# A four-layer attention whose value and output weight matrices are multiplied together ahead of use

## The edit

The product of the value and the output weights of a layer (`fold`, 256 by 256) is made by four bfloat16 matmuls of 256 columns, and the value bias times the output weights by four of one column; the host hands the value weights over transposed. The product is split into a high and a low part, and the value projection takes three matmuls in place of two. What the value blocks give is then the next layer's input itself, so `project_out` with its splits is gone, in the last layer too. The fold of layer i+1 stands at step j = 4 of layer i; that of layer 0 stands ahead of the first projection. The two value blocks of the first half move behind the last scores; the last turn stands in the middle of the second of them. The next layer's key and query projections of the first half stand between the two value blocks of the second half, and its value projection behind them.

```diff
-def three_parts(pe_out, nc, w_hi, w_lo, m_hi, m_lo, chunks, last_inc=None):
+def three_parts(pe_out, nc, w_hi, w_lo, m_hi, m_lo, chunks, opens=True, closes=True):
 
     n = 3 * len(chunks)
     i = 0
     for k in chunks:
         for w, m in ((w_hi, m_hi), (w_hi, m_lo), (w_lo, m_hi)):
-            last = nc.tensor.matmul(pe_out, w(k), m(k), start=(i == 0), stop=(i == n - 1))
+            last = nc.tensor.matmul(pe_out, w(k), m(k), start=(opens and i == 0), stop=(closes and i == n - 1))
             i += 1
     return last
...
-        self.w = chip.sb("b_w", [P, 4, NC, D], F32R, ctx)
-        self.w_in, self.wo_in, self.b_in, self.w_ready, self.order_sem = (
-            chip.sem("b_" + s) for s in ("win", "woin", "bin", "wok", "sord"))
-
...
-    def load_qkv(self, sp, i):
-        for n in range(3):
+        self.w = chip.sb("b_w", [P, 2, NC, D], F32R, ctx)
+        self.w_in, self.vo_in, self.b_in, self.w_ready = (chip.sem("b_" + s) for s in ("win", "voin", "bin", "wok"))
+
+    def load_qk(self, sp, i):
+        for n in range(2):
             sp.dma_start(self.raw[:, n], self.matrices[n][i].rearrange("(k p) n -> p k n", p=P))\
                 .then_inc(self.w_in, 16)
 
-    def load_o(self, sp, i):
-        sp.dma_start(self.raw[:, 3], self.matrices[3][i].rearrange("(k p) n -> p k n", p=P)).then_inc(self.wo_in, 16)
+    def load_vo(self, sp, i):
+        for n in range(2, 4):
+            sp.dma_start(self.raw[:, n], self.matrices[n][i].rearrange("(k p) n -> p k n", p=P))\
+                .then_inc(self.vo_in, 16)
 
     def load(self, sp):
...
+        self.load_vo(sp, 0)
 
     def split(self, pool):
-        pool.wait_ge(self.w_in, 48)
-        for m in (1, 0, 2):
-            if m == 0:
-                op = self.nc.gpsimd.tensor_scalar(self.w[:, m], self.raw[:, m], self.SCALE, None, ALU.mult)
-            else:
-                op = self.nc.gpsimd.tensor_copy(self.w[:, m], self.raw[:, m])
-            op.then_inc(self.w_ready, 1)
+        pool.wait_ge(self.w_in, 32)
+        self.nc.gpsimd.tensor_copy(self.w[:, 1], self.raw[:, 1]).then_inc(self.w_ready, 1)
...
 
         K_FIRST = [(0, 1, 0, 0, FIRST), (1, 1, 1, 0, FIRST + 1)]
-        Q_FIRST = [(2, 0, 0, 0, FIRST), (3, 0, 1, 0, FIRST + 1)]
+        Q_FIRST = [(2, 0, 0, 0, SECOND), (3, 0, 1, 0, SECOND + 1)]
...
-                sp.wait_ge(w_ready, i * 3 + 3)
-                weights.load_qkv(sp, i + 1)
-                sp.wait_ge(wo_ready, i + 1)
-                weights.load_o(sp, i + 1)
+                sp.wait_ge(w_ready, i * 2 + 2)
+                weights.load_qk(sp, i + 1)
+                sp.wait_ge(vo_mm, i + 1)
+                weights.load_vo(sp, i + 1)
 
         @block.tensor
         def _(pe):
...
 
+            def fold(i):
+
+                pe.wait_ge(vo_in, i * 32 + 32)
+                pe.wait_ge(bv_ready, i + 1)
+                for m in range(NC):
+                    for k in range(NC):
+                        nc.tensor.matmul(ps[:, O_BANK, m * D:(m + 1) * D], w_raw[:, 2, k, m * P:(m + 1) * P],
+                                         w_raw[:, 3, k, :], start=(k == 0), stop=(k == NC - 1))
+                for c in range(NC):
+                    for k in range(NC):
+                        last = nc.tensor.matmul(ps[:, O_BANK + 1, c:c + 1], w_raw[:, 3, k, c * P:(c + 1) * P],
+                                                bv[:, k:k + 1], start=(k == 0), stop=(k == NC - 1))
+                last.then_inc(vo_mm, 1)
+
             def project_v(half):
 
                 for bank in range(2):
                     for u in range(2):
                         rows = slice((half * 4 + bank * 2 + u) * P, (half * 4 + bank * 2 + u + 1) * P)
                         last = two_parts(ps[:, T_BANK + bank, u * D:(u + 1) * D],
-                                         [x[:, k, rows] for k in range(NC) for x in (chip.h_hi, chip.h_lo)],
-                                         [w[:, 2, 0, :], w[:, 2, 0, :], w[:, 2, 1, :], w[:, 2, 1, :]])
+                                         [x[:, k, rows] for k in range(NC) for x in (chip.h_hi, chip.h_hi, chip.h_lo)],
+                                         [x[:, k, :] for k in range(NC) for x in (vo_hi, vo_lo, vo_hi)])
                     last.then_inc(v_mm, 1)
 
             def layer(i, last_layer):
...
 
-                def values(half, c):
+                def values(half, c, first=0, last=NJ):
+
+                    chunks = range(first, last)
                     pe.wait_ge(t_lo, i * NJ + 4 * (half + 1))
+                    if half:
+                        pe.wait_ge(o_lo, i * OB + (2 + c))
+                    elif last_layer:
+                        pe.wait_ge(vo_lo_done, LAST * 2 + 2)
+                    else:
+                        pe.wait_ge(vo_lo_done, i * 2 + 4)
                     cc = slice(c * P, (c + 1) * P)
-                    three_parts(ps[:, O_BANK + c, :], nc,
-                                lambda k: v_hi[:, k, cc], lambda k: v_lo[:, k, cc],
-                                lambda k: pt_hi[:, k, halfcols(half)], lambda k: pt_lo[:, k, halfcols(half)],
-                                range(NJ)).then_inc(o_mm, 1)
-
-                def project_out(half):
-                    pe.wait_ge(o_lo, i * OB + NC * (half + 1))
-                    if half:
-                        pe.wait_ge(f_lo, i * OB + (1 + NC))
-                    else:
-                        pe.wait_ge(s_exp, i * NJ + 7)
-                        pe.wait_ge(wo_ready, i + 1)
-                    for c in range(NC):
-                        wc = [w[:, 3, k, c * P:(c + 1) * P] for k in range(NC)]
-                        two_parts(ps[:, SECOND + c, :], [wc[0], wc[0], wc[1], wc[1]],
-                                  [x[:, k, halfcols(half)] for k in range(NC) for x in (a_hi, a_lo)])\
-                            .then_inc(f_mm, 1)
-
-                pe.wait_ge(f_lo, i * OB + 1)
+                    mm = three_parts(ps[:, O_BANK + c, :], nc,
+                                     lambda k: v_hi[:, k, cc], lambda k: v_lo[:, k, cc],
+                                     lambda k: pt_hi[:, k, halfcols(half)], lambda k: pt_lo[:, k, halfcols(half)],
+                                     chunks, opens=(first == 0), closes=(last == NJ))
+                    if last == NJ:
+                        mm.then_inc(o_mm, 1)
+
+                pe.wait_ge(o_lo, i * OB + 1)
                 project(K_SECOND)
-                pe.wait_ge(pj_lo, i * PJ + 4)
+                pe.wait_ge(pj_lo, i * PJ + 2)
                 project(Q_SECOND)
                 pe.wait_ge(v_los, i * VB + VB // 2)
                 project_v(1)
...
@@ -1553,30 +1563,31 @@
                     scores(j)
                     if j >= 2:
                         turn(j - 2)
-                    if j >= NJ - 2:
-                        values(0, j - (NJ - 2))
+                    if j == FOLD_STEP and not last_layer:
+                        fold(i + 1)
+                values(0, 0)
                 turn(NJ - 2)
-                project_out(0)
+                values(0, 1, 0, NJ // 2)
                 turn(NJ - 1)
+                values(0, 1, NJ // 2, NJ)
+                values(1, 0)
                 if not last_layer:
-                    pe.wait_ge(w_ready, i * 3 + 6)
-                    pe.wait_ge(f_lo, i * OB + (1 + NC))
+                    pe.wait_ge(w_ready, i * 2 + 4)
+                    pe.wait_ge(o_lo, i * OB + (1 + NC))
                     pe.wait_ge(s_exp, i * NJ + NJ)
                     project(K_FIRST)
-                values(1, 0)
+                    project(Q_FIRST)
                 values(1, 1)
                 if not last_layer:
+                    pe.wait_ge(v_los, i * VB + VB)
                     project_v(0)
-                project_out(1)
-                if not last_layer:
-                    pe.wait_ge(pj_lo, i * PJ + (PJ + 2))
-                    project(Q_FIRST)
-
-            pe.wait_ge(w_ready, 3)
+
+            pe.wait_ge(w_ready, 2)
+            fold(0)
             project(K_FIRST)
+            project(Q_FIRST)
+            pe.wait_ge(vo_lo_done, 2)
             project_v(0)
-            pe.wait_ge(pj_lo, 2)
-            project(Q_FIRST)
             with pe.Fori(0, LAST) as i:
                 layer(i, False)
...
                 nc.scalar.activation(w[:, m], w_raw[:, m], ACT.Copy, scale=scale).then_inc(sem, 1)
+
+            def keep_fold(i):
+                act.wait_ge(vo_mm, i + 1)
+                nc.scalar.activation(vo_hi[:].rearrange("p k n -> p (k n)"), ps[:, O_BANK, :], ACT.Copy)\
+                    .then_inc(vo_hi_done, 1)
 
             def keep(blocks, i):
...
@@ -1619,14 +1635,8 @@
                     if half + c == 0:
                         act.wait_ge(b_ready, i * 2 + 2)
                     act.wait_ge(o_mm, i * OB + (half * NC + c + 1))
-                    nc.scalar.activation(a_hi[:, c, halfcols(half)], ps[:, O_BANK + c, :], ACT.Identity,
```

(186 more changed lines are left out.)

## The program it belongs to

```python
x = layernorm(x) * (1 + ca) + sa
for i in range(4):                       # Wq, Wk, Wv, Wo and the biases are bfloat16
    q = x @ Wq[i] + bq[i]
    k = x @ Wk[i] + bk[i]
    v = x @ Wv[i] + bv[i]
    attn = softmax(q @ k.T / 16) @ v     # float32
    x = attn @ Wo[i] + bo[i]
```

## The kernel as it stood

| what | value |
| --- | --- |
| median of three runs | 1215.2 us (1211.83 to 1219.28) |
| profiled execution | 1224.3 us, of which the span is 1222.5 us |
| TensorE busy | 1150.9 us, 94% of the span |
| VectorE busy | 821.6 us, 67% |
| ScalarE busy | 621.7 us, 51% |
| stretch of the second attention | 709 to 990 us of the span; TensorE busy 271.02 us, VectorE 164.11, ScalarE 127.75; granted clock 0.99 |

### Its profile

The page is one execution under the profiler, slowest core; times in us unless marked ns, Lnnn a source line. Parts: engine busy times, 40 slices in busy tenths (PEclk is TensorE's granted clock), DMA queues, the critical chain, the costliest instruction groups (busy, mean ns, idle before and its releaser), DMA issues. The chain is left out here.

```text
span 1222.5 us, 15288 instructions
## 1 busy us (share of the span) xinstructions
PE 1150.9 (94%) x5476; PEld 790.2 (65%) x5476; DVE 821.6 (67%) x1159; ACT 621.7 (51%) x856; POOL 213.9 (17%) x165
## 2 busy tenths in 40 slices
PE   7889999999999999888999999999999868999997
PEld 6554554455455544457888678887878746788885
DVE  7687777777777774455666666564737557677776
ACT  3346666666666667441222265454625325566663
POOL 4200101101010100041544200000000035444430
PEclk8889999999999999987999999999999998999999
DMA  3000000000000000023333000000000010754542
GB/s 131 0 1 1 1 1 1 1 1 1 1 1 1 1 1 1 27 79 109 111 119 107 17 14 19 0 17 0 4 0 1 1 47 27 193 153 137 145 121 69
DMA packets 27624, 50.73 MB, mean 41 GB/s; under 512 B 7184, under 2 KB 14096, under 8 KB 27568
## 3 DMA queue, kind: packets, MB, share of 16 engines
q1 hardware_dynamic: 27568, 49.99, 14.1%
HBM read 48.61 MB, written 1.38 MB: 41 GB/s over the span
## 5 line engine op out<-in xcount | busy, mean ns | idle before, releaser
L787 DVE TENSOR_REDUCE ac_mxp<-ps 128x2 f32<-128x1024 f32 (+1 forms) x337 | 316.5, 965 | 96.5 <-PE ps L608 96.5
L762 ACT ACTIVATE ac_p<-ps 128x1024 f32<-128x1024 f32 x256 | 248.5, 1022 | 111.7 <-PE ps L617 111.6
L608 PE MATMUL ps<-a_kk,ac_qa 128*128 128x512 f32 x512 | 191.4, 432 | 14.4 <-DVE ac_mxp L787 12.9
L617 PE MATMUL ps<-ac_qb,a_kk 128*128 128x512 f32 x512 | 161.9, 399 | 0.4 <-ACT ac_qb L692 0.2
L608 PEld LDWEIGHTS ps<-a_kk,ac_qa 128*128 128x128 f32 x512 | 89.6, 191 | 111.1 <-DVE ac_mxp L787 87.0
L1265 ACT ACTIVATE e_a<-ps 128x512 f32<-128x512 f32 x102 | 60.9, 598 | 159.6 <-PE ps L325 158.8
L631 PE MATMUL ps<-ac_p,a_vall 128*32 128x512 f32 x1024 | 136.0, 604 | 0.0
L1179 DVE TENSOR_TENSOR e_hl<-e_hf,e_hh 128x512 fp32r<-128x512 f32 x96 | 100.6, 1088 | 42.3 <-ACT e_hh L1284 41.6
L617 PEld LDWEIGHTS ps<-ac_qb,a_kk 128*128 128x128 f32 x512 | 95.0, 189 | 30.0 <-ACT ac_p L762 9.0
L325 PE MATMUL ps<-h_hi,e_wh 128*128 128x512 f32 x272 | 109.2, 401 | 0.0
L325 PE MATMUL ps<-h_lo,e_wh 128*128 128x512 f32 x272 | 108.5, 399 | 0.0
(11 more groups left out here) (265 smaller groups left out, 1820.8 us busy)
## 6 DMA issues: line engine op xcount, KB each, us to landing
e_cwb<-e_cwd SPq DMA_DIRECT2D x64, 256.0 KB, 3.9
e_raw<-in_experts SPq DMA_DIRECT2D x34, 256.0 KB, 2.6
e_cwb<-e_cwd SPq DMA_DIRECT2D x16, 512.0 KB
e_raw<-in_experts SPq DMA_DIRECT2D x17, 384.0 KB, 3.2
mo_w<-in_wmod SPq DMA_DIRECT2D x2, 1536.0 KB, 8.1
x_tok<-in_x SPq DMA_DIRECT2D x2, 512.0 KB, 4.6
out_x<-s_o SPq DMA_DIRECT2D x2, 512.0 KB, 3.2
ap_rk<-in_rep_k SPq DMA_DIRECT2D x1, 512.0 KB, 8.6
```

Source lines behind the costliest of these rows:

```text
L608: last = nc.tensor.matmul(ps[:, bank + i, :], qa[:, u % 2, j * P:(j + 1) * P], kk[g % 2][:, h, half * HALF:(half + 1) * HALF], start=True, ...
L617: last = nc.tensor.matmul(ps[:, bank + i, :], kk[group_of(u)[0] % 2][:, first + i, kt * P:(kt + 1) * P], qb[:, u % 2, :], start=True, stop ...
L762: nc.scalar.activation(probs[:, step % SLOTS, h:h + 2, :], ps[:, bank:bank + 2, :], ACT.Exp, scale=SCALE).then_inc(score_free, 1)
L787: nc.vector.tensor_reduce(flat[:, p:p + size], ps[:, bank:bank + size, :], AX.X, ALU.max)\
```

## On the chip

New time over old: 0.9871, so faster.

The kernel after takes 1202.32 us (median of four runs, 1195.71 to 1202.75) against 1217.24 us for the kernel before in the same comparison: a ratio of 0.9871, 95% interval 0.9827 to 0.9915. So it is faster, by about 15 us. In a second comparison on another occasion the unchanged kernel after took 1200.93 us against 1215.74 us (0.989, interval 0.9857 to 0.9922). The profiled execution took 1195.7 us, with a span of 1193.9 us.

The account below looks back on a forecast made before the run. The prediction took TensorE to bound the second attention, busy 271 of 281 us. Savings of 25.8 us against added costs of 13.7 us left 12.1 us less, or 1203.1 us, range 1198 to 1210.

Parts of the forecast that it names:

- TensorE bounds this stretch: Second attention: TensorE is busy 271 of 281 us, so time follows its instructions and few waits; VectorE and ScalarE have time to spare.
- 15.7 us for the 64 output-projection matmuls: Output projection: eight matmuls take 1.96 us; two such rows per layer in four layers go, saving 15.7 us.
- 9.1 us of waits as gone: TensorE's split waits disappear: attended values 4.6 us, layer's result 2.1 us, last layer's wait for the last turn 2.4 us.
- 1 us for matmuls that are slow behind the last layer's wait: Last layer: matmuls behind the last turn's wait are slower, one 0.63 us against 0.40; 1 us saved.
- 4 us for four folds: Added folds: four 256-column and four tiny matmuls each, at 0.12 us or less, about 1 us per fold, 4 us.
- 7.7 us for the wider value projection: Value projection: 16 more matmuls of 256 columns per layer, 64 in all at 0.12 us, adding 7.7 us.
- 2 us for the start and for new waits: Added: 1 us for the first fold and its bias copy ahead of the first projection, 1 us for small new waits.
- The rival in which VectorE can't hold the pace of the last score steps: Last score steps: VectorE, with the fold's splits, makes each wait; 4 us per layer gives 1219 us; no separate chance given.
- a gain within 1%: Whole kernel: faster by over 1% given 0.46, within 1% 0.50, slower by over 1% 0.04.

## Looking back

### Why the prediction was right, and where its sum was off

The main cause: in the second attention TensorE bounds the kernel, and the change takes 18.4 us out of that stretch (294.8 to 276.4 us in the profiled executions), mostly by placing other matmuls where TensorE had waited for ScalarE and VectorE to split a block: 9.1 us of such waits are gone, 4.6 on the attended values, 2.1 on a layer's result and 2.4 on the last turned block. Order and fold were also tried one without the other. The new order without the fold shortened the stretch by 12.1 us and the program by 0.7% (1208.1 against 1215.7 us). The fold in the old order made the stretch 1.8 us longer and the program 0.4% slower (1220.7 against 1215.7 us). So the order is the larger part, and the fold pays only with it: then it gives the other 6.3 us. With everything else as after and only the last turn moved out of the value block, the stretch was 291.7 us and the program only 0.26% faster than before.

- The prediction said that TensorE bounds this stretch and that VectorE and ScalarE have time to spare. Right: after the change TensorE is busy 270.6 of 276.4 us, VectorE 166.0, ScalarE 123.0.
- It took 15.7 us for the 64 output-projection matmuls. Right: by the distance between starts they had cost 15.6 us.
- It took 9.1 us of waits as gone, with half a value block on either side of the last turn. Right, and this is the step on which all hangs. The 9.1 us are gone; with the turn behind the block instead, 9.5 us of waits stood in their place, 2.37 us in each layer. One split of a turned block keeps TensorE waiting 2.4 us if nothing stands behind the turn; twelve matmuls at 0.233 us are 2.8 us and cover it.
- What it did not see: the output projection was itself such a cover. It stood between the last two turns, so removing it with the order left as it was uncovered a wait of 2.46 us in every layer. With the fold in the old order, waits rose by 5.0 us and TensorE's work fell by 5.2 us. The prediction added the fold and the order as if each paid by itself; the sum is right only with both.
- It took 1 us for matmuls that are slow behind the last layer's wait. Too small: before, such matmuls of the last layer cost 1.5 us above the usual price (granted clock 0.51 from 973.60 to 977.00 us), and eleven at the start of the stretch another 1.5 us (0.59 from 709.92 to 714.10 us); the profile after has none, with a granted clock of 1.00 in the whole stretch. All four profiles of orders in which no turn's split is waited for by 2.4 us are free of slow matmuls at the turns; in all three with such waits they follow some of the waits. The slow start can't be put down to the change. It lies ahead of every changed wait on a split, and in the five profiles with the fold the same wait of 2.6 us stands ahead of the first fold, and the clock fell at its end or just behind it in two of them. So 1.5 of the 18.4 us may be chance; what decides was not settled.
- It took 4 us for four folds. Too large: they cost 2.1 us. The matmuls of one column follow one another at 26 ns, not at the 0.12 us that the prediction used as a bound.
- It took 7.7 us for the wider value projection. It cost 7.1 us more than before, the slow matmuls at the start of the stretch not counted: its matmuls start 0.117 us apart, not 0.12.
- It allowed 2 us for the start and for new waits. They came to 1.3 us: 0.7 us more ahead of the first fold and three waits of 0.2 us at turns.
- The rival in which VectorE can't hold the pace of the last score steps did not happen: those steps show no wait beyond the 0.2 us.

So the forecast of 1203.1 us lay 0.8 us from the measured 1202.3 us, but with a sum of 12.1 us where the stretch shows 18.4. That it came so near is in part luck: the kernel before was 2 us slower in the comparison than in the runs that the forecast started from (1217.2 against 1215.2 us), and the measured medians differ by 14.9 us, less than the stretches. The prediction also gave a gain within 1% a little more chance than a larger one; measured were 1.3%, with an interval of 0.85 to 1.73%. Of the missing 6.3 us the slow matmuls are 2.0, the folds 1.9, the new waits 0.7 and the value projection 0.6. Of the 1.1 us left, the prediction took the turns as unchanged, but by the distance between starts they add up to 25.6 us in place of 27.3; the other groups together come out some 0.5 us the other way. The rest of the program varies by itself: in seven profiles it took 917 to 928 us with the same code, and its part from 400 us to the stretch was shortest (288 to 289 us) in the two profiles where the granted clock there was 0.99, and 292 to 297 us in the five where it was 0.97 or 0.98. The profiled execution of before was also longer (1224.3 us) than any of its timed runs (up to 1221.3). How much of the 18.4 us an average execution gains was therefore not measured directly; the intervals of the two timed comparisons of the kernel after have 10 to 17 us in common.

Matmuls of 512 columns started 0.43 us apart where the granted clock was at its lower level, and about 0.23 us apart where it was 1.00. The Trainium skill says in "TensorE: Matmul & The Clock Gate" (section "Wait — 56ns, not 53.3ns?") that neighbouring matmuls start N/1.2 GHz apart at the lower level, 426.7 ns for 512 columns, and 215.7 ns apart at the upper one. The trace agrees on the first; at the upper level it shows a little more than the page.

### What to carry to other kernels

Before taking out work, ask which wait it hides: the output projection hid a 2.4 us split, and removing it without a new cover lost all that was gained. A chain of transpose, two-step split and use wants as much independent work behind the transpose as the split takes; here twelve matmuls, 2.8 us, covered 2.4 us, and splitting one accumulation into two halves around the transpose made that place at no cost that shows. Measure a change by the stretch between two marks outside it: in two profiles of the kernel after, the stretch repeated within 0.1 us, where the time of the whole program varied by several. Look at the granted clock of the stretch as well: the three profiles with 2.4 us waits lose 3.0 to 5.0 us to it.

### What was not expected of the hardware

A wait of 2.4 us can cost more than its length. With the last turn behind the whole value block, behind two of four such waits the next matmuls of 512 columns started 0.43 us apart, at a granted clock of 0.50 to 0.52, the lower of the two levels (1.2 GHz, against 0.23 us at 2.4 GHz). That held for seven or eight matmuls and cost 1.5 to 1.6 us; behind the other two waits, of the same length, the granted clock stayed at 1.00. The wait of 2.6 us ahead of the first fold shows the same in five profiles: the clock fell around its end in two and stayed at 1.00 in three. With one-column matmuls the starts lay 26 ns apart (sixteen took 0.41 us).
